# All products with v and sums of chunks 1 to 6 in one block behind the next chunk's first q tile, with eight slots of probabilities

**Trace summary.** The page is one execution under the profiler, slowest core; times in us unless marked ns, Lnnn a source line. Parts: engine busy times, 40 slices in busy tenths (PEclk is TensorE's granted clock), DMA queues, the critical chain, the costliest instruction groups (busy, mean ns, idle before and its releaser), DMA issues. The chain is left out here.

```text
span 601.8 us, 9279 instructions
## 1 busy us (share of the span) xinstructions
PE 577.0 (96%) x3320; PEld 329.7 (55%) x3320; DVE 457.9 (76%) x658; ACT 338.7 (56%) x412; POOL 246.5 (41%) x211
## 2 busy tenths in 40 slices
PE   6999899999998999999999988999999999999997
PEld 5853656657566566585664763444444454444443
DVE  5865997868869788696795786889998799945182
ACT  1556274573763836628346536778776778445440
POOL 3268366464651764916062410000004529313383
PEclk8999999999999999999999999999999999999999
DMA  9926010320411403202001159677777967789766
GB/s 307 402 90 211 14 49 10 105 106 1 176 35 35 177 0 131 81 13 95 0 1 71 71 191 379 261 282 288 271 270 307 420 228 263 296 333 356 230 252 209
DMA packets 41223, 105.57 MB, mean 175 GB/s; under 512 B 3168, under 2 KB 3936, under 8 KB 36576
## 3 DMA queue, kind: packets, MB, share of 16 engines
q1 hardware_dynamic: 39840, 103.70, 46.6%
q10 hardware_dynamic: 1344, 1.37, 0.8%
HBM read 63.11 MB, written 41.94 MB: 175 GB/s over the span
## 5 line engine op out<-in xcount | busy, mean ns | idle before, releaser
L1466 PE MATMUL ps<-h_sb,w_q 128*128 (+1 forms) x488 | 111.3, 383 | 2.7 <-ACT xo L1533 2.6
L1765 PE MATMUL ps<-w_q,h_q 128*128 128x512 bf16 x448 | 96.9, 379 | 0.0
L1848 POOL TENSOR_TENSOR xo<-xo,b2s 128x512 f32<-128x512 f32 x32 | 52.6, 1675 | 70.8 <-DMA xo<-x_dram 52.7
L1466 PEld LDWEIGHTS ps<-h_sb,w_q 128*128 128x128 bf16 x488 | 46.9, 99 | 55.8 <-ACT xo L1533 3.9
L1765 PEld LDWEIGHTS ps<-w_q,h_q 128*128 128x128 bf16 x448 | 43.8, 98 | 52.9
L1533 ACT ACTIVATE xo<-ps,b1s,sc 128x1024 f32<-128x1024 f32 x48 | 57.7, 1205 | 26.0 <-PE ps L1466 17.9
L715 ACT ACTIVATE q_hi<-ps,bq_sb 128x512 fp32r<-128x512 f32 x32 | 22.0, 688 | 83.5 <-DVE ps L945 77.4
L729 ACT ACTIVATE prob<-ps 77x1024 f32<-77x1024 f32 x64 | 61.7, 1014 | 12.2 <-PE ps L474 12.2
L1633 DVE TENSOR_REDUCE hmax<-xo 128x1024 f32 (+1 forms) x48 | 57.1, 1213 | 7.8 <-ACT xo L1533 7.7
L1194 POOL TENSOR_TENSOR xt_lo<-xr,xt_hi 128x512 fp32r<-128x512 f32 x28 | 35.8, 1298 | 54.8 <-ACT xt_hi L708 54.7
L1825 DVE SCALAR_TENSOR_TENSOR xo<-ps,hs,xo 128x512 f32<-128x512 f32 x32 | 23.3, 746 | 40.7 <-POOL xo L1848 40.7
(11 more groups left out here) (187 smaller groups left out, 1118.2 us busy)
## 6 DMA issues: line engine op xcount, KB each, us to landing
h_dram<-xo SPq DMA_DIRECT2D x48, 512.0 KB, 2.8
h_sb<-h_dram SPq DMA_DIRECT2D x16, 1024.0 KB, 11.2
x_dram<-x SPq DMA_DIRECT2D x8, 1024.0 KB, 4.5
xo<-x_dram SPq DMA_DIRECT2D x8, 1024.0 KB, 4.9
x<-h_dram SPq DMA_DIRECT2D x8, 1024.0 KB, 7.9
x<-in_x SPq DMA_DIRECT2D x7, 1024.0 KB, 5.8
xr<-in_x_t SPq DMA_DIRECT2D x28, 256.0 KB, 2.9
out<-xo SPq DMA_DIRECT2D x7, 1024.0 KB, 8.4
```

Source lines behind the costliest of these rows:

```text
L1466: mm = nc.tensor.matmul(ps[:, 2 * (m % 2) + s, :], w1_q[:, k, m * P:(m + 1) * P], xq_t[:, one(2 * j + s), k, :], start=(k == 0), stop=(k = ...
L1765: mm = nc.tensor.matmul(ps[:, 4 * s + t, :], h_q[s][:, m, t * P:(t + 1) * P], w2_q[:, m, :], start=(m == 0), stop=(m == MF - 1))
L1848: nc.gpsimd.tensor_tensor(xo[:, s, t, :], xo[:, s, t, :], b2s[:], ALU.add).then_inc(xb_on, 1)
```

**Timings so far.**

| What | us |
|---|---|
| median of 3 runs (601.28 to 606.2) | 603.9 |
| the profiled execution: its own time, its span | 603.55, 601.8 |
| TensorE busy in the span | 577.0 (96%) |
| VectorE, ScalarE, GpSimd busy | 457.9, 338.7, 246.5 |
| TensorE's waits for VectorE between 68 and 325 us, all lines | 4.6 |
| chunk 4: start of the transposes of the maxima, of output tile 0 of chunk 3 | 192.74, 199.92 |
| scores by token, tile 2: start in chunk 4, start in chunk 5 | 186.69, 226.47 |
| copy of a product with v out of BC (ScalarE L739) | 0.58 |
| scaling of a q tile (VectorE L945) | 0.70 |

**Reference program.**

```python
def reference(x, ctx, g_xattn, g_ffn, Wq, bq, Wk, bk, Wv, bv, Wo, bo, w1, b1, w2, b2):
    q, k, v = heads(layernorm(x) @ Wq.T + bq), heads(ctx @ Wk.T + bk), heads(ctx @ Wv.T + bv)
    attn = softmax(q @ k.T / sqrt(32))
    x = x + tanh(g_xattn[0]) * (join(attn @ v) @ Wo.T + bo)
    y, sx = quant(layernorm(x))          # round(y / s), s = max|y| / 127, one s per tensor
    h = gelu((y @ quant(w1).T + b1) * (sx * sw1))
    h, sh = quant(h)
    return x + tanh(g_ffn[0]) * (h @ quant(w2).T + b2) * (sh * sw2)
```

**Modification.** TensorE runs the four `values` and `sums` of chunks 1 to 6 as one block in the next step, behind its first q tile; only chunk 7 keeps them between its scores. `prob` has eight slots in place of four, so no exponential waits for sums of its own chunk. Nine matmuls of output tile 0 stand where three stood, and eight of tile 1 ahead of the last scores. ScalarE copies the block's four products around the first q tile's `q_high`, and centres tiles 0 and 1 of chunk i-2 (`centre2`) behind these copies; VectorE takes the maxima of the centred tiles 0 and 1 (`amax2`) ahead of the reciprocals. The rounding of w1 and its narrowing move inside the step, and the constructor is given a DMA scratch size.

```diff
@@ -36,7 +36,7 @@
 NC = B * S // CH
 PAIRS = HEADS // 2
 GROUPS = HEADS // 4
-SLOTS = 4
+SLOTS = 8
 MQ = 4
 KEPT = 2
 EPS = 1e-5
...
@@ -279,6 +279,10 @@
 
             return (W0, W1, BC, BS)[t]
 
+        def in_one_block(c):
+
+            return 1 <= c < LAST
+
         def out_bank(c, t):
 
             if c == LAST:
...
@@ -583,8 +587,15 @@
                     if i == 1:
                         pe.wait_ge(wc_lo_on, KD)
                     project_q(i, 0)
-                    values(i - 1, GROUPS - 1)
-                    sums(i - 1, GROUPS - 1)
+                    if in_one_block(i - 1):
+                        for g in range(GROUPS - 1):
+                            values(i - 1, g)
+                            sums(i - 1, g)
+                        sums(i - 1, GROUPS - 1)
+                        values(i - 1, GROUPS - 1)
+                    else:
+                        values(i - 1, GROUPS - 1)
+                        sums(i - 1, GROUPS - 1)
                     project_q(i, 1)
                     if batch(i) != batch(i - 1):
                         pe.wait_ge(k_split_hi, 4 * batch(i) + 4)
...
@@ -612,27 +623,35 @@
                     else:
                         idle_turns(nc, sh, W1, 16)
                     scores_by_key(i, 1)
-                    values(i, 0)
-                    sums(i, 0)
+                    if i == LAST:
+                        values(i, 0)
+                        sums(i, 0)
                     if older:
                         pe.wait_ge(x1_on, TT * (i - 2) + 3)
-                    project_out(i - 1, 0, 0, 3)
+                    project_out(i - 1, 0, 0, 3 if i == LAST else 9)
                     scores_by_key(i, 2)
-                    values(i, 1)
-                    sums(i, 1)
+                    if i == LAST:
+                        values(i, 1)
+                        sums(i, 1)
                     if i == 1:
                         pe.wait_ge(w1max_on, KD + 1)
                         nc.tensor.transpose(ps[:, W1, 0:P], wmax[:, 0:1].to_broadcast([P, P]),
                                             sh.ident[:]).then_inc(w1max_mm, 1)
-                    project_out(i - 1, 0, 3, ALL)
-                    scores_by_key(i, 3)
+                    project_out(i - 1, 0, 3 if i == LAST else 9, ALL)
+                    if i == LAST:
+                        scores_by_key(i, 3)
                     if i == 1:
                         pe.wait_ge(w1max_on, KD + 2)
                     if older:
                         pe.wait_ge(x1_on, TT * (i - 2) + 4)
-                    project_out(i - 1, 1, 0, 6 if i == LAST else ALL)
-                    values(i, 2)
-                    sums(i, 2)
+                    if i == LAST:
+                        project_out(i - 1, 1, 0, 6)
+                        values(i, 2)
+                        sums(i, 2)
+                    else:
+                        project_out(i - 1, 1, 0, 8)
+                        scores_by_key(i, 3)
+                        project_out(i - 1, 1, 8, ALL)
 
                 def last_steps():
                     values(LAST, GROUPS - 1)
...
@@ -724,8 +743,9 @@
 
                     if c == 0 and p == 2:
                         act.wait_ge(wc_lo_on, KD)
-                    if c or p >= SLOTS:
-                        act.wait_ge(sum_mm, GROUPS * c + p // 2 - 1)
+                    if c and p == 0:
+                        act.wait_ge(sum_mm, GROUPS * c)
+                        act.wait_ge(av_mm, GROUPS * c)
                     nc.scalar.activation(prob[0:NK, p % SLOTS, :].rearrange("p (s n) -> p s n", s=2),
                                          ps[0:NK, 2 * (p % 2):2 * (p % 2) + 2, :], ACT.Exp).then_inc(exp_on, 1)
 
...
@@ -808,14 +828,18 @@
                     older, nxt = i >= 2, n < NC
                     if batch(i) != batch(i - 1):
                         split_k(batch(i))
+                    if in_one_block(i - 1):
+                        c_copy(i - 1, 0)
+                    q_high(i, 0)
+                    for g in range(1 if in_one_block(i - 1) else GROUPS - 1, GROUPS):
+                        c_copy(i - 1, g)
                     if older:
+                        centre2(i - 2, 0)
                         centre2(i - 2, 1)
-                    for m in range(KD):
+                    if 2 <= i < 2 + KD:
+                        round_w1(i - 2)
+                    for m in range(1, KD):
                         q_high(i, m)
-                        if m == 0:
-                            c_copy(i - 1, GROUPS - 1)
-                        if i == 2 and m == 0:
-                            round_w1(0)
                     if nxt:
                         row_copy(n)
                         xt_high(n, 0)
...
@@ -827,24 +851,25 @@
                     c_high(i - 1, 1)
                     exponentials(i, 2)
                     exponentials(i, 3)
-                    c_copy(i, 0)
+                    if i == LAST:
+                        c_copy(i, 0)
                     c_high(i - 1, 2)
                     c_high(i - 1, 3)
                     exponentials(i, 4)
                     exponentials(i, 5)
-                    c_copy(i, 1)
+                    if i == LAST:
+                        c_copy(i, 1)
                     if nxt:
                         xt_high(n, 2)
                         xt_high(n, 3)
+                    exponentials(i, 6)
+                    exponentials(i, 7)
                     if older:
                         centre2(i - 2, 2)
                         centre2(i - 2, 3)
-                    exponentials(i, 6)
-                    exponentials(i, 7)
-                    centre2(i - 1, 0)
-                    c_copy(i, 2)
-                    if 2 <= i <= KD:
-                        round_w1(i - 1)
+                    if i == LAST:
+                        centre2(i - 1, 0)
+                        c_copy(i, 2)
 
                 def last_steps():
                     c_copy(LAST, GROUPS - 1)
...
@@ -1078,10 +1103,11 @@
 
                 def step(i):
                     older = i >= 2
-                    if older:
-                        amax2(i - 2, 1)
                     q_scale(i, 0)
                     q_low(i, 0)
+                    if older:
+                        amax2(i - 2, 0)
+                        amax2(i - 2, 1)
                     reciprocals(i - 1)
                     q_scale(i, 1)
                     token_max(i, 0)
...
@@ -1111,9 +1137,6 @@
                         w1_column()
                     if i + 2 < NC:
                         stats1(i + 2)
-                    if older:
-                        amax2(i - 2, 2)
-                        amax2(i - 2, 3)
                     if i == 1:
                         w1_scale()
                     residual(i - 1, 0)
...
@@ -1121,7 +1144,11 @@
                     if i < LAST:
                         residual(i - 1, 1)
                         stats2(i - 1, 1)
-                    amax2(i - 1, 0)
+                    if older:
+                        amax2(i - 2, 2)
+                        amax2(i - 2, 3)
+                    if i == LAST:
+                        amax2(i - 1, 0)
 
                 def last_steps():
                     residual(LAST - 1, 1)
...
@@ -1267,13 +1295,13 @@
                 def step(i):
                     n = i + 1
                     nxt = n < NC
-                    if i == 2:
-                        narrow_w1(0)
                     if nxt and i >= 2:
                         for t in range(TT):
                             add_bias(n, t)
                     if i in (LAST - 2, LAST - 1):
                         normalize2(i - (LAST - 2))
+                    if 2 <= i < 2 + KD:
+                        narrow_w1(i - 2)
                     if nxt:
                         xt_low(n, 0)
                         xt_low(n, 1)
...
@@ -1293,8 +1321,6 @@
                             add_bias(n, t)
                     if n + 1 < NC:
                         rstd_1(n + 1)
-                    if 2 <= i <= KD:
-                        narrow_w1(i - 1)
 
                 def last_steps():
                     for g in range(GROUPS):
...
@@ -1877,7 +1903,7 @@
         "b2": np.asarray(L0_ffn_b2), "g_xattn": np.asarray(g_xattn), "g_ffn": np.asarray(g_ffn),
         "eye": np.eye(P, dtype=np.float32), "group_ones": group_ones,
     }
-    nc = bacc.Bacc("TRN2", target_bir_lowering=False, num_devices=1)
+    nc = bacc.Bacc("TRN2", target_bir_lowering=False, num_devices=1, dynamic_dma_scratch_size=256)
     args = [nc.dram_tensor("in_" + name, data[name].shape, mybir.dt.from_np(data[name].dtype),
                            kind="ExternalInput").ap() for name in _ORDER]
     out = nc.dram_tensor("out_0", (B * S, D), F32, kind="ExternalOutput").ap()
```

More of the change, by code:

```diff
@@ L572, in first_step @@
                     project_v(1, range(KD // 2, KD))
-                    pe.wait_ge(prob_padded, 1)
+                    pe.wait_ge(prob_padded, 2)
```

(5 more changed lines are left out.)

**Forecast.** TensorE was taken to bound the attention. Waits of 3.1 and 2.1 us less 0.7 saved made 4.5 us a step, 27 us in six steps, hence 631 us, 8 times in 10 between 619 and 643.

**Outcome.** The changed kernel takes 639.84 us (median of 4 runs, 637.79 to 640.29) against 604.37 us before: a ratio of 1.06, 95% interval 1.0567 to 1.0633, so it is 35.5 us slower. The profiled execution has a span of 638.1 us against 601.8.

What follows compares the result with a forecast made beforehand.

Steps and rivals of the forecast that it cites:

- this chain: Copy, two rounds of centring and maximum, reciprocals, scaling, maximum over scores: TensorE stands about 3.1 us before the next scores by token.
- the output product, pulled forward: Chunk before's output product comes 1.8 us earlier; its first nine matmuls wait for three GpSimd low halves, 2.1 us a step.
- fewer changes between matmul shapes: Three changes of matmul shape in and out of products with v and sums go, saving an estimated 0.7 us a step.
- the predicted sum of 27 us: Total predicted loss over six steps, at 4.5 us a step.
- the sum for one step, 4.5 us: Predicted net loss in each step: 3.1 + 2.1 - 0.7 us.

**Why the direction and the rough size were right, and which steps were off.**

The main cause of the slowdown is the place of two centrings and two maxima. It is not the block of products and sums, which takes 7.29 us where the same instructions took 7.42 one by one. The change put ScalarE's centring of tiles 0 and 1 behind the copy of the block's last product, and VectorE's two maxima of these tiles ahead of the reciprocals. So the reciprocals (3.35 us) started 10.8 us after the block's start, though their sums were ready at 6.6 us. The scaling and the maximum over scores that follow them in VectorE's order came late, and TensorE stood 2.5 us a step before the second scores by token. Moving the two centrings between the copies, and nothing else, brought the changed kernel from 639.84 to 620.19 us, 19.7 of the 35.5 us lost; leaving the centrings and taking the reciprocals ahead of the two maxima instead brought it to 623.99. Putting the new order alone into the kernel before made it 15.8 us slower. The rest of the loss is mainly the output product, which was pulled forward and met its operands too early, and the last chunk's step; both are told below.

The Trainium skill's page "Trainium Architecture — The Big Picture" says under "Inside one NeuronCore" that each engine has its own instruction stream and that engines meet only through semaphores. This trace agrees, with its other side: within a stream a blocked instruction holds up ready ones, and VectorE stood 5.43 us before a maximum.

Point by point:

- The prediction said that TensorE would wait 3.1 us a step behind this chain. The wait measured 2.5 us, and TensorE's q tile with the wait behind it grew by 2.67 us: right in kind, over by 0.4. The chain was counted a little long: the reciprocals started 10.8 us after the block's start, and had been put at about 11.2.
- It said that the output product, pulled forward, would wait 2.1 us a step for GpSimd's low halves. In chunk 4's step, where the clock did not fall, output tiles 0 and 1 grew by 2.09 us: three waits for low halves, 1.38 us together, and the starts around them. Taking three matmuls instead of nine ahead of the scores cures this in part only: with that edit alone a step gained 0.7 to 0.8 us at equal clock, but the clock fell in more steps and the kernel took 641.87 us. With the centring and the last step mended too it took 613.84 us, and 1.17 us a step were left: TensorE still waited for a low half (0.39 us) and for the exponentials (0.48 us).
- It gave 0.7 us a step back for fewer changes between matmul shapes. This step failed: no row of the kernel before showed such a gain, and 0.13 us came of it. Four products and sums take 7.42 us one by one and 7.29 us in a block. In the block, going from sums to the next product costs what going from sums to a full-width matmul cost before: eight sums take 0.99 to 1.00 us to the next start there, against 0.97 to 0.98.
- It left out the last chunk's step. There the centring of tiles 2 and 3 moved behind the last exponentials, in front of the copy that frees the bank for the last product. The wait for that copy, in the changed kernel:

```profile
357.45 1.06 PE L491 MATMUL ps<-prob,v 128*32 128x512 f32 x8
357.76 0.72 ACT L783 ACTIVATE cen<-x,mv 128x512 f32<-128x512 f32 x1
...
360.83 0.72 ACT L783 ACTIVATE cen<-x,mv 128x512 f32<-128x512 f32 x1 [0.81 <-DVE amax L1037]
361.45 0.57 ACT L759 COPY c_sb<-ps 128x512 f32<-128x512 f32 x1
...
362.16 1.06 PE L491 MATMUL ps<-prob,v 128*32 128x512 f32 x8 [2.79 <-ACT c_sb L759]
```

  Three centrings, the second and the third waiting for the maximum of the one before, stand between a product and its copy. The last stretch, from the last chunk's scores by key to the hidden layer's first results, took 57.65 us instead of 53.44; in the run that put tiles 2 and 3's centring back ahead of the last exponentials, besides mending the centring of tiles 0 and 1 and the output product's nine matmuls, it took 53.67.
- It left out the clock. In two of the six steps TensorE's granted clock fell behind the wait, and such a step took 1.4 to 1.5 us more (44.74 and 44.80 us against 43.29). This (3.0 us in all), the last stretch (4.2 us) and the first step's waits for the scale of w1 (2.3 us) make 9.5 us, a little more than the 8.5 us between the predicted sum of 27 us and the measured 35.5. So the 631 us forecast was low, though the range (619 to 643) held the 639.84.

That the sum for one step, 4.5 us, came so close to the 4.66 us of chunk 4's step is partly luck: the wait was put 0.4 us too high and the gain from the block nearly 0.6 us too high, and the two errors take most of each other away.

What stays open: whether any place for the output product would let the block pay. No run moved it further back. The eight slots of `prob`, the DMA scratch size and the new places of w1's rounding and narrowing were not run alone either; all of them are still in the kernel of 613.84 us, so what they cost or gain is part of the 9.5 us by which it is above the kernel before.

**What to carry to other kernels.**

When work is gathered into a block, look at what the other engines had queued between its parts: an instruction placed behind the block's last result holds up everything after it in that engine's order. Ask of each instruction put ahead of a long one (here 3.35 us of reciprocals) when its own input comes, not only how long it runs; here two of 0.69 us delayed it by 4.2 us. Work pulled forward to fill the gap also needs its operands earlier, and TensorE may then stand before the engine that makes them, as here before GpSimd's low halves.

**What the hardware showed that was not expected.**

Almost the same wait did and did not lower TensorE's clock. In one step of the changed kernel the second scores by token waited 2.52 us (`[2.52 <-DVE neg_max L988]`, at 244.98), in the next step 2.50 us:

```profile
288.27 1.37 PE L445 MATMUL ps<-k_hi,q_hi 128*128 128x308 f32 x4 [2.50 <-DVE neg_max L988]
```

Two windows right behind the two waits (the column before the last two is the granted clock):

```profile
288.27:291.00 2.73, 2.73 (x8) 2.44 (x9) 2.44 (x3) 0.69 (x1) 0.00 (x0) 0.50 0.00 0
...
245.00:248.40 3.40, 3.40 (x16) 2.88 (x17) 3.09 (x4) 0.69 (x1) 0.00 (x0) 1.00 0.00 0
```

After 2.50 us the clock was 0.50, that is 1.2 GHz, and the matmuls of the next q tile started 0.43 us apart; after 2.52 us it stayed at 2.4 GHz and they started 0.23 us apart. It came back within the tile. The Trainium skill's page "TensorE: Matmul & The Clock Gate" says under "What's actually happening" that the gate has two levels only, half rate and full; these windows agree (0.50 and 1.00). A still shorter wait was followed by the low level too: in the kernel before with the new order alone, scores by token waited 1.94 us, and 1.4 us after that wait's end the granted clock was 0.51 (233.11 to 235.00). No run here tells what decides between the cases.
